# Attention value sums normalised where they lie, and two weights folded into one

### What is the reference?

```python
tok = wte[x]                                   # 16 x 512 tokens, width 192
Q, V = ln(tok) @ W_proj.T, tok @ W_val.T
trace = 0.99 * trace0 + 0.1 * einsum('bhip,bhiq->hpq', Q[:, :, :-2], V[:, :, 2:]) / denom
h = einsum('bhsp,hpq->bhsq', shift(Q), trace) @ W_out.T
q, k, v = split(layernorm(h) @ w_qkv)          # 12 heads of 16
h = h + (softmax(q @ k.T * 192**-0.5) @ k) @ w_out
h = h + gelu(layernorm(h) @ W0.T + b0) @ W1.T + b1
```

### What was edited?

Per batch, the transposes of the value sums, of the normalised heads and of the normalised h0 go. ScalarE copies the value sums out of PSUM, SBUF-to-SBUF DMAs move the 16 denominator rows of each head into another tile, onto the partitions of its 16 value rows, and VectorE takes reciprocals and products on tiles of 128x512 (`divide`). The output product and h0 use a rounded part and a remainder of both operands (fp32r), made by ScalarE and GpSimd. M and the q/k weight, with its column means taken off, are multiplied once; q and k are then projected straight from the shifted ln(tok), and multiplied by the deviations of h0, which go through DRAM to lie along the free axis (`scale`). In the warm-up the sequence without scores is replaced by an order of its own, and five pieces of the feed-forward weight mixing move from the token stage to the last attention sequence. The last batch's output product moves into the first feed-forward sequence.

```diff
-LATE_MAX_AT = 4
+LATE_MAX_AT = 5
 H0_AT = (0, 1)
 KEYS_AT = (2, 3)
-NORM_AT = (5, 6)
-PROJECT_AT = (8, 10, 11)
-LAST_SUMS_AT = 9
-SUMS_AT = (13, 21)
-HEADS_AT = (14, 15)
+PROJECT_AT = (8, 10, 12)
+HIGH_AT = (13, 14)
+DIVIDE_AT = (4, 7)
+SPLIT_AT = (5, 9)
 OUT_AT = (16, 19)
-EARLY_MAX_AT = 17
-SPLIT_MAX_AT = (17, 16)
-VALUES_AT = (6, 10, 14, 18, 22)
-LAST_VALUES_AT = 1
-
-
-
-MAX_AT = [(1, 0, 0, 0, 1), (1, 0, 0, 2, 0), (0, 0, 0, 0, 0), (1, 0, 0, 0, 1),
-          (1, 0, 0, 0, 0), (1, 0, 0, 0, 0), (2, 2, 0, 0, 0), (1, 0, 0, 0, 0),
-          (1, 0, 0, 1, 1), (1, 0, 0, 0, 0), (2, 0, 0, 1, 1), (1, 0, 0, 1, 1),
-          (1, 0, 0, 0, 0), (2, 0, 0, 0, 1), (1, 0, 2, 0, 0), (1, 0, 0, 0, 0),
-          (1, 0, 0, 2, 0), (2, 0, 0, 0, 0), (1, 0, 2, 0, 0), (0, 0, 0, 1, 1),
-          (0, 0, 0, 0, 1), (1, 0, 0, 0, 0), (1, 0, 1, 0, 0), (1, 0, 0, 0, 0)]
+EARLY_MAX_AT = 18
+SPLIT_MAX_AT = 16
+VALUES_AT = (6, 10, 13, 19, 22)
+LAST_VALUES_AT = 2
...
+LNX_PIECES = [(0, 0, 0, 0, C), (0, C, 1, 0, P - C), (1, 0, 1, P - C, D - P), (1, P // 2, 1, P - C, D - P)]
 USES = [(0, 0), (0, 2), (1, 0), (2, 1), (3, 1)]
+OUT_USES = [(0, 0), (0, 1), (1, 0), (2, 2), (2, 3), (3, 2)]
...
                 dve.scalar_tensor_tensor(out=trace[:, :, :], in0=trace_ps, scalar=UPDATE, in1=t0[:, :, :],
                                          op0=ALU.mult, op1=ALU.add).then_inc(c_m, 1)
-                for ij in range(4, 9):
-                    mix(dve, ij)
...
                 for i in range(2):
                     for h in range(TH // 2):
-                        last = pe.matmul(M_ps[:, i, :], wpn[:, h, i * C:(i + 1) * C], X[:, h, :],
+                        last = pe.matmul(M_ps[:, i, :], wpn[:, h, i * P:(i + 1) * P], X[:, h, :],
                                          start=(h == 0), stop=(h == TH // 2 - 1))
                 last.then_inc(t_m, 1)
+                for c in range(2):
+                    for h in range(TH // 2):
+                        last = pe.matmul(MT_ps[:, c, :], X[:, h, c * C:(c + 1) * C], wpn[:, h, :],
+                                         start=(h == 0), stop=(h == TH // 2 - 1))
+                last.then_inc(t_m, 1)
+
+            def token_fold(pe):
+                pe.wait_ge(c_m, 8)
+                pe.wait_ge(v_wp, 6)
+                for i in range(2):
+                    for c in range(2):
+                        last = pe.matmul(N_ps[:, i, :], MT[:, c, i * P:(i + 1) * P], wqk_s[:, c, :],
+                                         start=(c == 0), stop=(c == 1))
+                last.then_inc(t_m, 1)
...
+            def store_rstd(n):
+                wait_apart(sp, p_r2, 2 * n + 2, passed)
+                sp.dma_start(rstd_d.rearrange("o (t p) -> p (o t)", p=P), rstd2[:, :],
+                             allow_slow_non_contiguous=True).then_inc(d_rs, 16)
+
+            def load_rstd(n):
+                wait_apart(sp, v_x, 3 * n, passed)
+                wait_apart(sp, d_rs, 16 * n + 16, passed)
+                sp.dma_start(rstd_b[:, :], rstd_d.to_broadcast([P, S])).then_inc(d_rb, 16)
 
...
+            def shift(to, of, up, down, done):
+                for j in range(4):
+                    sp.dma_start(to[32 * j + up:32 * j + up + HD, :], of[32 * j + down:32 * j + down + HD, :]).then_inc(done, 16)
+
+            def move_first(n):
+                wait_apart(sp, a_o, 3 * n + 1, passed)
+                wait(sp, v_at, 2 * n - 1)
+                shift(sums_pair, o_pair, 0, HD, d_o[0])
+
+            def move_second(n):
+                wait_apart(sp, d_o[0], 64 * n + 64, passed)
+                sp.wait_ge(a_o, 3 * n + 2)
+                shift(sums_pair, o_one, HD, HD, d_o[1])
+                shift(o_pair, o_one, HD, 0, d_o[1])
+
+            def move_third(n):
+                wait_apart(sp, a_o, 3 * n + 3, passed)
+                wait(sp, v_at, 2 * n)
+                shift(sums_one, o_one, 0, HD, d_o[2])
...
+            def lnx_low(n):
+                pool.wait_ge(a_lh, 2 * n + 1)
+                pool.tensor_tensor(lx[:, 2, :], lnxf[:, 0, :], lx[:, 0, :].bitcast(F32), ALU.subtract).then_inc(l_ll, 1)
+                wait_apart(pool, l_ll, 2 * n + 1, passed)
+                pool.wait_ge(a_lh, 2 * n + 2)
+                pool.tensor_tensor(lx[P // 2:P, 1, :], lnxf[P // 2:P, 1, :], lx[P // 2:P, 1, :].bitcast(F32),
+                                   ALU.subtract).then_inc(l_ll, 1)
+                wait_apart(pool, l_ll, 2 * n + 2, passed)
+
+            def low(n, c):
+                pool.wait_ge(a_ah, 2 * n + c + 1)
+                pool.tensor_tensor(atc[:, 2 * c + 1, :], (o_pair, o_one)[c][:, :], atc[:, 2 * c, :].bitcast(F32),
+                                   ALU.subtract).then_inc(p_al, 1)
...
-            def zh_copy(n, c, bank=7):
-                width = (P, D - P)[c]
-                act.wait_ge(t_zt, 2 * n + c + 1)
+            def lnx_high(n, c):
+                act.wait_ge(d_x, 64 * (n + 1) if isinstance(n, int) and n < 2 else 48 * n + 32)
                 wait(act, t_pr, 3 * n)
-                act.copy(zc0[0:width, c, :], ps[0:width, bank, :]).then_inc(a_zh, 1)
-
-            def x_copy(n, c, bank=7):
-                act.wait_ge(t_pr, 3 * n + c + 1)
+                act.copy(lx[:, c, :], lnxf[:, c, :]).then_inc(a_lh, 1)
+
+            def high(n, c):
+                act.wait_ge(v_x, 3 * n + c + 1)
                 if c == 0:
-                    wait(act, p_rest, 3 * n)
-                    wait(act, t_kt, 2 * n)
                     wait(act, d_pt[0], 16 * n)
-                act.copy(x[:, c, :], ps[:, bank, :]).then_inc(a_x, 1)
-                act.wait_ge(a_x, 3 * n + c + 1)
                 act.copy(part[0][:, c, :], x[:, c, :]).then_inc(a_hi, 1)
...
 
             def o_copy(n, g):
                 act.wait_ge(t_pv, 6 * n + 2 * g + 2)
-                wait(act, t_to, 3 * n + g)
-                act.copy(o[:, :], ps[:, 6, :]).then_inc(a_o, 1)
-
-            def aT_copy(n, c):
-                act.wait_ge(t_at, 2 * n + c + 1)
-                wait(act, t_op, 2 * n)
-                act.copy(aT[:, c, :], mb[0:C, :]).then_inc(a_at, 1)
-
-            def sequence(b, par, main=True, first=False, front=True, last=False):
+                if g == 0:
+                    wait(act, p_al, 2 * n - 1)
+                elif g == 1:
+                    wait(act, p_al, 2 * n)
+                else:
+                    act.wait_ge(d_o[1], 128 * n + 128)
+                act.copy((o_pair, o_one, o_one)[g][:, :], ps[:, 6, :]).then_inc(a_o, 1)
+
+            def a_high(n, c):
+                act.wait_ge(v_at, 2 * n + c + 1)
+                if c == 0:
+                    wait(act, t_op, 2 * n)
+                act.copy(atc[:, 2 * c, :], (o_pair, o_one)[c][:, :]).then_inc(a_ah, 1)
...
-            def normalise(n, i):
-                dve.wait_ge(p_r2, 2 * n + i + 1)
-                if i == 0:
-                    wait(dve, t_zt, 2 * n)
-                    wait(dve, d_y, 16 * (n - 3))
-                for t in (2 * i, 2 * i + 1):
-                    dve.tensor_scalar(z[:, t, :], h0[:, t, :], mv2[:, t, 0:1], rstd2[:, t:t + 1],
-                                      ALU.subtract, ALU.mult).then_inc(v_z, 1)
-
-            def z_low(n, c, bank=7):
-                dve.wait_ge(a_zh, 2 * n + c + 1)
-                at, to, rows = LOW_PLACES[c]
-                dve.tensor_tensor(zc0[at:at + rows, to, :], ps[0:rows, bank, :], zc0[0:rows, c, :].bitcast(F32),
-                                  ALU.subtract).then_inc(v_zl, 1)
+            def lnx_low(n):
+                dve.wait_ge(a_lh, 2 * n + 2)
+                dve.tensor_tensor(lx[:, 2, :], lnxf[:, 0, :], lx[:, 0, :].bitcast(F32), ALU.subtract).then_inc(l_ll, 1)
+                dve.tensor_tensor(lx[P // 2:P, 1, :], lnxf[P // 2:P, 1, :], lx[P // 2:P, 1, :].bitcast(F32),
+                                  ALU.subtract).then_inc(l_ll, 1)
+
+            def scale(n, c, bank=7):
+                dve.wait_ge(t_pr, 3 * n + c + 1)
+                if c == 0:
+                    dve.wait_ge(d_rb, 16 * n + 16)
+                    wait(dve, p_rest, 3 * n)
+                    wait(dve, t_kt, 2 * n)
+                dve.tensor_tensor(x[:, c, :], ps[:, bank, :], rstd_b[:, :], ALU.mult).then_inc(v_x, 1)
...
-            def weigh(n, par, g):
-
-                heads = mb[:, :].rearrange("p (t h c) -> p t h c", t=NT, h=4)
-                dve.wait_ge(t_to, 3 * n + g + 1)
-                dve.reciprocal(recip[:, :, :, :], heads[:, :, :, HD:HD + 1]).then_inc(v_rc, 1)
-                dve.wait_ge(v_rc, 3 * n + g + 1)
-                wait(dve, t_at, 2 * (n - 1))
-                dve.tensor_tensor(at[par][:, :, 64 * g:64 * (g + 1)].rearrange("p t (h d) -> p t h d", h=4),
-                                  heads[:, :, :, 0:HD], recip[:, :, :, :].to_broadcast([P, NT, 4, HD]),
-                                  ALU.mult).then_inc(v_nm, 1)
...
+            def divide(n, c):
+                if c == 0:
+                    wait_apart(dve, d_o[1], 128 * n + 128, passed)
```

(187 more changed lines are left out.)

389 lines of the change are left out of this document (221 added, 168 removed), and 5 rows, old and new, of the table MAX_AT.

### What does the profiler show before the change?

The page is one execution under the profiler, slowest core; times in us unless marked ns, Lnnn a source line. Parts: engine busy times, 40 slices in busy tenths (PEclk is TensorE's granted clock), DMA queues, the critical chain, the costliest instruction groups (busy, mean ns, idle before and its releaser), DMA issues.

```text
span 1216.0 us, 21451 instructions
## 1 busy us (share of the span) xinstructions
PE 1114.4 (92%) x6372; PEld 658.9 (54%) x6372; DVE 856.9 (70%) x1984; ACT 722.6 (59%) x991; POOL 429.2 (35%) x455
## 2 busy tenths in 40 slices
PE   1987479999999999999999999999998779999998
PEld 0875324344444444444444444544433469999998
DVE  4877578787777877877778778777773275555662
ACT  0663214666766766676667667666667555555552
POOL 7763460230212202202123022121201177777773
PEclk9999667999999999999999999999999989999999
DMA  6226381224133152251342424413302212222211
GB/s 191 79 61 207 97 174 55 91 80 131 62 97 121 63 130 93 80 139 52 104 115 67 130 84 85 133 50 106 106 27 85 77 45 86 89 81 78 78 52 40
DMA packets 95424, 113.12 MB, mean 93 GB/s; under 512 B 14289, under 2 KB 82608, under 8 KB 95376
## 3 DMA queue, kind: packets, MB, share of 16 engines
q1 hardware_dynamic: 91408, 103.08, 29.8%
q0 software_dynamic: 3968, 9.44, 2.8%
HBM read 66.07 MB, written 44.04 MB: 91 GB/s over the span
## 4 chain that ended last, share of the span: by engine, by line
PE 74%; DVE 10%; POOL 6%; issue 5%; ACT 4%; DMA 1%; ACTq 0%; SPq 0%; DVEq 0%
PE ps L1117 15%; PE ps L1086 12%; PE ps L1104 9%; PE ps L1429 8%; PE ps L1439 6%; DVE mx L963 5%; PE ps L1070 5%; POOL tok L301 5%; PE ps L1138 4%; PE ps L1050 3%; PE ps L1441 3%; PE ps L1125 2%; ACT wide L867 1%; PE ps L639 1%; PE ps L1061 1%
## 5 line engine op out<-in xcount | busy, mean ns | idle before, releaser
L963 DVE TENSOR_REDUCE mx<-ps 128x1 f32<-128x512 f32 x768 | 503.0, 687 | 146.5 <-PE ps L1086 141.9
L867 ACT ACTIVATE wide<-ps 128x1024 f32<-128x1024 f32 x384 | 381.4, 1022 | 57.1 <-PE ps L1104 55.6
L1117 PE MATMUL ps<-wide,kaug 128*32 128x512 f32 x1536 | 184.7, 598 | 1.1 <-ACT wide L867 1.1
L1086 PE MATMUL ps<-k_even,q_even 96*128 96x512 bf16 x384 | 144.4, 402 | 5.6 <-DVE mx L963 4.4
L1086 PE MATMUL ps<-wide 96*128 96x512 bf16 x384 | 137.5, 383 | 4.6 <-DVE mx L963 2.6
L767 POOL TENSOR_TENSOR rstd<-ve,half 128x2 f32<-128x2 f32 x32 | 23.8, 745 | 323.9 <-DVE ve L943 323.9
L775 POOL TENSOR_TENSOR rest<-x,part 128x512 f32<-128x512 f32 x48 | 55.6, 1158 | 229.7 <-ACT part L842 229.7
L1359 ACT ACTIVATE wide<-ps,b 128x512 f32<-128x512 f32 x96 | 66.8, 696 | 99.1 <-PE ps L1429 99.1
L1328 POOL TENSOR_TENSOR act_lo<-wide,act_hi 128x512 fp32r<-128x512 f32 x96 | 121.8, 1301 | 4.2 <-ACT act_hi L1362 4.2
L1429 PE MATMUL ps<-zc,w0c 128*128 128x512 f32 x480 | 120.7, 404 | 2.2 <-DVE zc L653 2.2
L1104 PE MATMUL ps<-wide 98*128 98x512 bf16 x384 | 113.8, 379 | 3.1 <-ACT wide L867 3.1
(11 more groups left out here) (149 smaller groups left out, 1608.8 us busy)
## 6 DMA issues: line engine op xcount, KB each, us to landing
parts_d<-part SPq DMA_DIRECT2D x48, 384.0 KB, 2.6
wide<-parts_d SPq DMA_DIRECT2D x288, 64.0 KB, 2.6
q_even<-parts_d SPq DMA_DIRECT2D x144, 64.0 KB, 2.9
k_even<-parts_d SPq DMA_DIRECT2D x144, 64.0 KB, 3.0
h_d<-h SPq DMA_DIRECT2D x16, 384.0 KB, 2.8
y_d<-z_or_y SPq DMA_DIRECT2D x16, 384.0 KB, 2.7
lnxb<-lnx_d SPq DMA_DIRECT2D x15, 383.2 KB, 4.1
lnx_d<-wide POOLq DMA_DIRECT2D x8, 384.0 KB, 11.3
```

The lines of the kernel that those rows point to most:

```text
L867: act.activation(E[:, u % 2, s % 4, :, :], ps[:, 2 * (s % 2):2 * (s % 2) + 2, :], ACT.Exp, scale=SCALE).then_inc(a_exp, 1)
L963: dve.tensor_reduce(mx[:, k % NT, k // NT:k // NT + 1], ps[:, 4 + k % 2, :], AX_X, ALU.max, negate=True).then_inc(v_mx, 1)
L1086: pe.matmul(ps[:, 4 + k % 2, :], qs[par][0:ST, h, t * P:(t + 1) * P], ks[par][0:ST, h, :], start=True, stop=True).then_inc(t_mx, 1)
L1117: last = pe.matmul(ps[32 * j:32 * j + 32, 6, :], kaug[par][:, t, 4 * (u // 2) + j, :], E[:, u % 2, j, i, :], start=(t == 0), stop=(t == NT ...
```

### How long did it take before?

| what | value |
|---|---|
| runs, median | 1220.6 us |
| profiled execution, its own time | 1217.68 us |
| its span | 1216.0 us |
| TensorE busy over the span | 1114.4 us (92%) |
| VectorE busy | 856.9 us (70%) |
| ScalarE busy | 722.6 us (59%) |
| GpSimd busy | 429.2 us (35%) |

### What was expected?

TensorE was taken to set attention's pace, with VectorE almost level after the change. From 1220.6 us it took off 48 for batches, 20 for the warm-up and 6 for the end: about 1146 us, between 1110 and 1182.

### Faster or slower?

Change in run time: +9.1%.

The kernel became slower: 1333.4 us median of four runs (1326.34 to 1335.41) against 1220.61 us, a ratio of 1.0914 with a 95% interval of 1.0871 to 1.0957. The forecast was 1146 us.

A forecast was written before the change was run, and what follows sets the result against it.

The forecast's parts named there:

- both engines level, so batches of about 45 us: Attention batches: TensorE about 42.5 us, VectorE about 41.5 us, waiting on each other, so about 45 us in place of 48.5.
- A slip in the sum: Attention: 3.2 us saved in each batch, taken as 48 us over 15 sequences.
- a way to be wrong: Attention: long reciprocals and the deviations' DMA chain stall VectorE; batches of 50 us, about 1235 us; chance of slower 0.05.
- The reciprocal: VectorE in each batch: two reciprocals over 512 elements, about 2.5 us each if the extra time grows with the elements.
- TensorE's saving: Each batch: 28 transposes removed, 4.3 us, and output product with h0 1 us less; TensorE from 47.8 to about 42.5 us.
- The warm-up: Ahead of attention, 66 us: loses mixing, transposes and normalising, still reduces 48 maxima one by one; 20 us less.
- The end: End of attention, where TensorE has gaps (24.18 us busy of 30): overlaps the feed-forward layer; 6 us less.

### Why was the prediction wrong?

**The main cause.** Two new delays end at the same point of each attention batch, the first scaling of q and k in step 8, and either of them by itself holds the batch at 54 to 57 us (54.5 with the long reciprocals alone, 56.4 with the trip alone) where it was 48.9 before. One is VectorE's work ahead of that point: two reciprocals of 3.34 us each, which reduce no maxima while they run. The other is the deviations' trip through DRAM: a store of 512 pieces of 4 bytes that landed after 7.8 us (median), then a load of 4.6 us, issued one after the other behind other DMAs. With the reciprocals cut to 64 columns the kernel took 1329.2 us; with the trip left out, 1301.8 us, of which 18.5 us are the warm-up; with both, 1203.8 us, against 1220.6 before the change and 1333.4 after. With the reciprocals cut and the trip kept, but its 2 KB stored as 128 pieces of 16 bytes, it took 1213.2 us. Short reciprocals gain 4 us in all and nothing in a batch while the small pieces stay, and leaving the trip out gains little in a batch while the long reciprocals stay. Full reciprocals with 16-byte pieces were not run; my estimate from the kernel without a trip is 1300 us or a little more.

**The step that failed: "both engines level, so batches of about 45 us".** The prediction added up VectorE's and TensorE's busy time over a whole batch, found both near 42 us, and let them fill each other. Neither engine is full in the changed kernel. One of its batches, and one of the kernel before (length, busy us of TensorE, its weight loads, VectorE, ScalarE and GpSimd, TensorE's clock, DMA):

```profile
538.06:592.81 54.75, 48.83 (x268) 21.46 (x267) 44.35 (x72) 32.63 (x43) 14.95 (x15) 0.94 0.40 104
...
518.49:567.49 49.00, 48.31 (x285) 23.11 (x283) 38.13 (x77) 33.95 (x46) 10.03 (x11) 1.00 0.37 97
```

In the first 17.9 us of that batch of the changed kernel, where the two divisions stand, VectorE was busy for 15.6 us and TensorE for 14.3; in the other 36.8 us TensorE was busy for 34.5 us and VectorE for 28.7. VectorE paces the first stretch and TensorE the second, so VectorE's work of the first cannot fill its gaps in the second. With the trip gone and the reciprocals whole, the batch was still 54.5 us. (A slip in the sum is small beside this: from 48.5 to 45 us are 3.5 us, not 3.2, 5 us over 15 sequences.)

**The trip had no term in the sum.** It was named, together with the long reciprocals, only as a way to be wrong, at a chance of 5%, with batches of 50 us and 1235 us in all. That figure does not follow from the prediction's own terms: 1.5 us more in 15 sequences, less the 26 us it took off at both ends, gives about 1217 us. Measured were batches of 55.3 us, a last sequence 14 us longer and first scores 7.5 us later, 1333.4 us in all. The chain is read from the change itself: h0, its statistics, GpSimd's power, a store, a load, the scaling, all between steps 1 and 8. The Trainium skill, page "DMA: Bandwidth & Descriptors", section "Rules for kernel authors", says that a last dimension that is not contiguous becomes one descriptor per element and should be rearranged. The runs agree: with 16-byte in place of 4-byte pieces the DMA queue moved 384 packets fewer for each store (512 - 128), and the same bytes landed after 2.5 us (median) and not 8.4, in two kernels with short reciprocals that differ in nothing else.

**The reciprocal was mis-sized, but that was the smaller part.** The estimate, from a reciprocal of 16 elements that took 70 ns more than a plain pass, was 2.5 us for 512. By that premise it should have been 2.9 us: 32 times 70 ns, and 0.69 us for a plain pass over 512. It took 3.34 us, and 0.54 us for 64 columns: 6.3 ns a column ((3344 - 542) / 448). The Trainium skill, page "VectorE: DVE Perf Modes", section "First, the fixed hardware budget", gives the reciprocal as an iterative divide with a repeat count of 8. At the 0.96 GHz of that page's specifications, and with one clock for each repeat, that would be an estimate of 8.3 ns a column; the measured 6.3 ns decides. VectorE's whole batch came to 44.35 us and not 41.5: 1.7 us of that are the two reciprocals, and about 1.5 us are two casts in the split of the maxima, which took 0.62 and 1.19 us beside GpSimd's work and 0.17 and 0.18 us before.

**TensorE's saving was over-estimated.** The forecast was 5.3 us a batch, down to 42.5 us. In the kernel without both delays a batch at a clock of 1.00 has TensorE busy for 45.05 us, against 48.2 to 48.3 us before: 3.2 us. Two sizes were off. A transpose was taken at the 0.155 us that its group's busy time gives; four in a row take 0.44 us in the chain of waits, so 28 are 3.1 us and not 4.3. The output product saves nothing: 24 rounded passes hold TensorE for 2.6 us a batch (six in 0.65 us), and the full-float32 product held it for the same, four tiles of 0.65 us. h0 went from 2.6 to 2.3 us. This is why even the kernel without both delays is hardly ahead of the 48.9 us before: a batch took 47.3 us at a clock of 1.00, and 48.4 us in the mean, with the batches at a lower clock.

**The clock took a part of it.** TensorE's granted clock was 1.00, its level of 2.4 GHz, in the even part of attention before. After, its mean there was 0.93, between that level and the one of 1.2 GHz. In the batch above, TensorE stood idle for 2.0 us up to 542.8 us and for 1.8 us up to 568.0 us, waiting for VectorE both times, and the clock was lower in the stretches around these:

```profile
541.40:546.60 5.20, 3.60 (x14) 0.93 (x15) 3.09 (x6) 1.92 (x3) 1.27 (x1) 0.77 0.10 16
...
565.00:575.00 10.00, 8.10 (x43) 4.30 (x45) 7.33 (x12) 5.79 (x7) 3.47 (x3) 0.83 0.45 144
```

Behind the idle time of 1.3 us up to 552.6 us it was 1.00. What a lower clock costs, two batches of the kernel without both delays show: the same 268 TensorE instructions were busy for 45.05 us at 1.00 and for 48.11 us at 0.93. In the changed kernel they were busy for 48.83 us, at 0.94. So nearly all of the 3.2 us that were saved in a batch came back as slower work.

**The warm-up was forecast 20 us shorter and got longer.** The first scores came at 199.6 us, 7.5 us later than before. The chain of waits of the changed kernel has the trip twice there, one after the other:

```profile
121.61 7.86 DMA rstd_d<-rstd
129.49 4.79 DMA rstd_b<-rstd_d
...
149.72 9.73 DMA rstd_d<-rstd
159.54 6.47 DMA rstd_b<-rstd_d
```

That is 29 us of chain, in which VectorE waited 11.7 and 12.1 us. Without the trip the first scores came at 181.1 us, 11 us earlier than before the change, so the new order does shorten the warm-up once the trip is out of it.

**The end was forecast 6 us shorter and was not.** From the last scores to the end it takes 264.2 us, before 263.7. The weight mixing that was moved into the last attention sequence stood ahead of the division there: 46.3 us from the last maximum to the last scores, against 32.3 us before, and 31.8 us with the mixing put into the warm-up. That kernel took 1327.6 us in all, which is not clear of the spread of the runs.

### What carries over to other kernels?

Where engines hand work to each other in a fixed order, compare them stretch by stretch, and follow each new chain from its first input to the point that needs it, with every DMA in it; busy totals that fit side by side do not show that they can. When taking away one suspect changes nothing, take away the next one together with it before acquitting the first: here each of two delays hid the other, and 130 us showed only when both were gone. A value that must change from partitions to the free axis should go through DRAM in runs that are as long as its tile has them.

### What did the runs show of the hardware?

A store of 2 KB from SBUF to DRAM landed after 7.8 us as 512 pieces of 4 bytes and after 2.5 us as 128 pieces of 16 (medians). The bytes were the same, so it was the pieces; their number and their size changed together, and no run tells these apart.

A cast of a 128x32 tile on VectorE took over six times as long when GpSimd was at work. In the kernel without both delays, VectorE (the two casts of the split of the maxima in one batch, then the same in the next split):

```profile
500.93 0.50 DVE L1128 CAST mhi<-mx 128x32 bf16<-128x32 f32 x1
501.47 1.19 DVE L1130 CAST mparts<-mhi 128x32 f32<-128x32 bf16 x1
...
517.48 0.17 DVE L1128 CAST mhi<-mx 128x16 bf16<-128x16 f32 x1
517.69 0.17 DVE L1130 CAST mparts<-mhi 128x16 f32<-128x16 bf16 x1
```

and GpSimd at the first of them:

```profile
498.01 3.39 POOL L889 TENSOR_TENSOR part<-rest,part 128x512 bf16<-128x512 f32 x3
501.35 1.27 POOL L859 TENSOR_TENSOR lx_or_zc<-lnxf,lx_or_zc 128x512 fp32r<-128x512 f32 x1
```

The cast from 501.47 ends at 502.66, with GpSimd's subtraction (501.35 + 1.27 = 502.62); 16 us later, with GpSimd idle, the same operation on half the columns takes 0.17 us. In the kernel before, where the split of 32 columns fell outside GpSimd's work, both casts took 0.17 to 0.18 us in 15 of 16 splits; in the one where GpSimd was at work the first took 1.70 us. The Trainium skill, page "SBUF — State Buffer", section "SBUF: two separate sides", says that VectorE (in its two-port modes) and GpSimd take a shared pair of ports exclusively, for a whole instruction. The trace agrees in that both casts end within 0.04 us of the end of a subtraction of GpSimd; whether they ran in such a mode, no run shows. TensorE stood idle for 1.7 us in that batch while it waited for the maxima behind these casts, which took 1.3 us longer than beside an idle GpSimd. No run took this away.
